# One place earlier for the copy of a round's sums on ScalarE

**Profiler page.** One profiled execution on the slowest core, in us unless ns is written; L12 is line 12 of the kernel. 1 busy time (PEld: TensorE's weight loads), 2 busy tenths in 40 slices (PEclk: granted clock), 3 DMA queues, 4 the chain that ended last, 5 costly groups with the idle time before them and its releaser, 6 DMA issues. The chain is left out here.

```text
span 839.5 us, 18177 instructions
## 1 busy us (share of the span) xinstructions
PE 754.9 (90%) x7116; PEld 253.6 (30%) x7116; DVE 718.6 (86%) x873; ACT 649.6 (77%) x1189; POOL 150.5 (18%) x222
## 2 busy tenths in 40 slices
PE   5457899999999999999999999999999999989996
PEld 3223432222222222222222222222222223345554
DVE  3457789999999999999999999999999997765556
ACT  3403459999999899989999999999999998864442
POOL 5311226340000000000000000000000250034443
PEclk9757769999999999999999999999999999999998
DMA  5422330201000000000000000000000000000001
GB/s 177 132 75 75 87 103 23 71 22 72 23 26 25 26 25 22 21 22 22 22 21 22 23 24 26 24 26 24 21 22 22 23 2 3 2 0 1 27 26 50
DMA packets 16893, 30.68 MB, mean 37 GB/s; under 512 B 4456, under 2 KB 12520, under 8 KB 16104
## 3 DMA queue, kind: packets, MB, share of 16 engines
q1 hardware_dynamic: 15688, 23.24, 8.4%
q10 hardware_dynamic: 1120, 6.29, 2.3%
HBM read 22.97 MB, written 5.77 MB: 34 GB/s over the span
## 5 line engine op out<-in xcount | busy, mean ns | idle before, releaser
L668 DVE TENSOR_REDUCE mx<-ps 128x1 f32<-128x1024 f32 x512 | 586.8, 1218 | 35.3 <-PE ps L980 35.2
L545 ACT ACTIVATE prob<-ps 128x512 f32<-128x512 f32 x1024 | 557.6, 595 | 61.4 <-PE ps L1014 50.0
L1028 PE MATMUL ps<-prob,vop 128*32 128x256 f32 x4096 | 327.9, 392 | 29.7 <-ACT acc_sb L534 29.7
L980 PE MATMUL ps<-kop,qop 48*128 48x512 f16 x1024 | 305.1, 392 | 14.0 <-DMA kop<-k_pieces 12.7
L1014 PE MATMUL ps<-qop,kop 51*128 51x512 bf16 x1024 | 311.9, 386 | 1.4 <-DVE wscale L852 0.8
L1028 PEld LDWEIGHTS ps<-prob,vop 128*32 128x32 f32 x4096 | 81.2, 108 | 234.3 <-issue 108.6
L1014 PEld LDWEIGHTS ps<-qop,kop 51*128 51x128 f16 x1024 | 61.5, 94 | 214.2 <-ACT prob L545 184.4
L393 POOL TENSOR_TENSOR mpc<-mx,zeros 128x16 bf16<-128x16 f32 x32 | 7.0, 220 | 517.1 <-DVE mx L668 517.1
L1137 PE MATMUL ps<-qop,upT 128*128 128x512 f16 x256 | 57.4, 379 | 6.6 <-DVE rest L784 6.4
L980 PEld LDWEIGHTS ps<-kop,qop 48*128 48x128 bf16 x1024 | 53.2, 94 | 25.8 <-issue 19.8
L445 POOL TENSOR_TENSOR prob<-rest,prob 128x512 f16<-128x512 f32 x32 | 37.0, 1167 | 44.5 <-ACT prob L564 44.5
(11 more groups left out here) (101 smaller groups left out, 387.0 us busy)
## 6 DMA issues: line engine op xcount, KB each, us to landing
qop<-q_pieces SPq DMA_DIRECT2D x64, 192.0 KB
q_pieces<-pcs SPq DMA_DIRECT2D x16, 192.0 KB, 3.3
fraw<-in_L_ffn_W_up ACTq DMA_DIRECT2D x2, 1024.0 KB, 8.0
xr<-in_L_attn_x SPq DMA_DIRECT2D x4, 512.0 KB, 7.6
fraw<-in_L_ffn_W_gate ACTq DMA_DIRECT2D x2, 1024.0 KB, 4.8
fraw<-in_L_ffn_W_down ACTq DMA_DIRECT2D x2, 1024.0 KB, 7.6
kop<-k_pieces SPq DMA_DIRECT2D x8, 192.0 KB
out<-kop SPq DMA_DIRECT2D x3, 512.0 KB, 2.9
```

The costliest lines, as they stand in the source:

```text
L545: nc.scalar.activation(prob[:, t % PSLOTS, :], ps[:, 4 + slot_of(t) % 3, :], ACT.Exp, scale=SCALE).then_inc(prob_done, 1)
L668: v.tensor_reduce(mx[:, c % 2, p:p + 1], ps[:, 2 * (p % 2):2 * (p % 2) + 2, :], AX.XY, ALU.max, negate=True).then_inc(max_done, 1)
L980: last = pe.matmul(ps[:, 2 * (p % 2) + half, :], qop[rows, c, j, P * st:P * (st + 1)], kop[rows, b, HG * hg + j, :], start=True, stop=True)
L1028: last = pe.matmul(ps[VW * j:VW * (j + 1), ACC, cols], vop[:, b, key_tile(t), HG * hg + j, :], prob[:, t % PSLOTS, cols], start=(group == ...
```

**Starting point.**

| what | before |
|---|---|
| time, median of 3 (lowest to highest) | 841.94 us (841.27 to 842.85) |
| time of the profiled execution | 841.34 us |
| its span | 839.5 us |
| TensorE matmul busy | 754.9 us (90%) |
| VectorE busy | 718.6 us (86%) |
| ScalarE busy | 649.6 us (77%) |
| one exponential (L545), 1024 of them | 595 ns mean |
| one reduction of a score pair (L668), 512 of them | 1218 ns mean |
| one copy of a round's sums (L534), 32 of them | 592 ns mean |

**Reference program.**

```python
scores = jnp.einsum('bsqhd,bthd->bqhst', qh, kh) * scale
probs = jax.nn.softmax(scores, axis=-1)
a_dot = jnp.einsum('bqhst,bthd->bsqhd', probs, vh)
...
out = a_dot * (1.0 - w) + a_mem * w
...
x = _layernorm(x + attention(x))
wu, wg, wd = ternary_quant(W_up), ternary_quant(W_gate), ternary_quant(W_down)
x = _layernorm(x + (jax.nn.silu(x @ wu.T) * (x @ wg.T)) @ wd.T)
```

**Patch.** ScalarE copies the sums of the round before behind the eighth exponential of a round (`t == 7`) instead of the ninth (`t == 8`); `HG` is 4. The copy of the last round, which stands behind all rounds, stays where it is.

```diff
@@ in the ScalarE program, quad(i, c), for t in range(TILES)
                     nc.scalar.activation(prob[:, t % PSLOTS, :], ps[:, 4 + slot_of(t) % 3, :], ACT.Exp,
                                          scale=SCALE).then_inc(prob_done, 1)
-                    if t == 2 * HG and not first:
+                    if t == 2 * HG - 1 and not first:
                         save_acc(*at(i, c, -1))
```

**After the run.** Faster: a run takes 2.2% less time than it did.

The kernel after takes 823.80 us (median of 5 runs, 822.23 to 824.20) against 842.50 us before (5 runs, among them the three of the table): a ratio of 0.9777, 95% interval 0.9763 to 0.9791, 18.7 us less. Predicted were 825.8 us, range 823.0 to 832.0.

What follows compares the result with a forecast made beforehand. Three engines were taken as almost level, held up each round by TensorE's wait for the copy. From 842.50 us, 31 times 0.556 us (17.2 us) less about 1 us for VectorE and the last rounds gave 825.8 us, range 823.0 to 832.0.

Steps and rivals of the forecast that it cites:

- The cause: TensorE's V products wait for ScalarE's copy of the accumulator bank in 31 rounds: 29.7 us, 0.96 us a round.
- The copy finds its input ready: In the new place the old round's last products end some 0.3 us earlier, so ScalarE should not wait.
- the term of one exponential: Copy one exponential earlier shortens TensorE's stall by 0.556 us a round; 31 rounds give 17.2 us at most.
- Three engines were said to run almost level: Where the change acts, three engines run almost level, and a wait breaks their rhythm once a round.
- VectorE as the second limit: VectorE's score-pair reductions idle 0.63 us a round; the 0.556 us gain fits, nearly without slack, some may come back.
- The ninth exponential is done in time: Moved back by a copy's slot, it should still free its bank before the score tile that reuses it.
- the strongest way to the other side: Ninth exponential, 0.48 us later, holds up the group's fourth score tile: about 845 us; slower by over 0.2% given 0.03.

**Why the prediction was right, and where a step was off.**

**The cause: right.** The prediction said that TensorE's wait for the copied accumulator bank, 0.96 us in each of 31 rounds, holds up the round. With ScalarE's order left alone and only TensorE's V products moved behind the next score tiles, so that they no longer met the copy, the kernel took 822.19 us, as little as with the change (823.80 us; the intervals of the two ratios overlap). So the 18.7 us are TensorE's shorter wait (29.7 us before, 10.3 us after), and that ScalarE lost its break of 0.56 us behind the copy was an effect of it.

**The copy finds its input ready: right.** It was said that the last products of the old round end some 0.3 us before the new place. After, only 2 of 32 copies wait, 2.3 us in all; in one round the products end at 307.09 us and the copy starts at 307.30. One place further up, behind the seventh exponential, every copy waited, 0.30 us in the round looked at, and the kernel took 826.69 us.

**The size of the gain: the term of one exponential was too small.** The prediction took an exponential as 0.556 us, the mean spacing of 21 of them, and called 17.2 us the most. The round became 0.62 us shorter. The mean mixes two spacings. In the trace before, the exponentials 7 and 8, then 8 and 9, and the ninth's score tile (L1014) stand so:

```profile
309.69 1.08 ACT L545 ACTIVATE prob<-ps 128x512 f32<-128x512 f32 x2
310.18 1.22 ACT L545 ACTIVATE prob<-ps 128x512 f32<-128x512 f32 x2
310.38 0.39 PE L1014 MATMUL ps<-qop,kop 51*128 51x512 bf16 x1
```

The three exponentials start at 309.69, 310.18 and 310.80, and the copy at 311.30. The eighth, whose score tile was waiting, follows the seventh after 0.49 us; the ninth follows after 0.62 us, since its score tile is issued (310.38) only behind the last V products of the old round. In its old place the copy stood behind that wait too. After, it follows the eighth exponential, started at 306.83, by 0.47 us. With the copy one place later than before, behind the tenth, whose score tile is early, the usual round grew by 0.50 us, not 0.62. That the time still fell into the range was in part luck: the gain of 18.7 us was 1.5 us more than what was called the most, and the range held it only because its lower end (823.0 us) lay below what 17.2 us allow (about 825 us).

**Three engines were said to run almost level: only two do.** ScalarE's exponentials behind the copy come every 0.48 us where nothing holds them, so that 32 of them and a copy would take some 16 us of a round of 18.8 (an estimate from that spacing). Level with TensorE is VectorE alone. The Trainium skill, "ScalarE: Activation LUTs", section "What ACT_TABLE_LOAD costs", states 186 ns and 0.833 ns an element where scale and bias are immediate values, with 93 ns of overlap back to back, which gives 520 ns for 512 elements as an estimate; the trace has 480 ns here, and that stands.

**VectorE as the second limit: right, but it took nothing back.** The prediction took off about 1 us for it and for the last rounds. VectorE's reductions start every 1.13 us; behind TensorE's wait the spacing was 1.85 us before and is 1.22 us after. Of 0.72 us that VectorE lost there the change took 0.63, and 0.09 us a round are left. That hardly more is left is shown by the kernel with the old place of the copy and the later V products: they lose no time to the copy, yet its round takes 18.79 us, VectorE is busy for 18.76 of them, and TensorE waits for reductions instead.

**The ninth exponential is done in time: right in this order of TensorE's work.** After, the fourth score tile of the group follows the third by 0.24 us, as two score tiles of a group do elsewhere. In two other kernels the same exponential was late, and the fourth tile's weight load waited for it: 0.26 us with the change and the later V products together, where TensorE has less work ahead of that tile, and 0.30 us with the copy behind the seventh exponential, where the copy itself was held up. Their rounds were 0.12 and 0.09 us longer than with the change alone, and the kernels took 825.66 and 826.69 us. So the hold-up that the prediction named as the strongest way to the other side exists, but this change does not meet it, and where it was met it cost some 0.1 us a round and not the whole gain.

**What to carry to other kernels.**

A wait that recurs in every round is priced by when its release comes, so ask what stands ahead of the releasing instruction in its engine's queue, with the waits of those instructions, and take their own starts and not a mean spacing. Once such a wait is short, look at once for the engine that has no idle time left in the round: here VectorE was busy for 18.76 of 18.81 us, and two further ways to shorten TensorE's wait won nothing. Next to nothing was left to win, and the exponential that they delayed cost some 0.1 us a round. A total that agrees with a theory is not its proof: lay the rounds side by side first.

**What the runs showed of the hardware that was not expected.**

With the copy behind the tenth exponential, TensorE stood 1.45 us a round (44.9 us in 31 rounds), and in four of the rounds its granted clock fell behind that wait. Six microseconds from the copy on in a usual round and in one of the four (the stretch, its length, the busy time of PE, PEld, DVE, ACT and POOL, the granted clock, DMA share and GB/s):

```profile
318.94:324.94 6.00, 5.34 (x60) 1.37 (x60) 4.88 (x5) 4.87 (x10) 0.41 (x2) 1.00 0.06 25
378.73:384.73 6.00, 5.35 (x44) 1.05 (x44) 3.46 (x4) 3.38 (x8) 0.00 (x0) 0.72 0.07 27
```

TensorE in the second of them, and once it is back:

```profile
379.38 0.94 PE L1028 MATMUL ps<-prob,vop 128*32 128x256 f32 x8 [1.44 <-ACT acc_sb L534]
380.26 0.60 PE L1014 MATMUL ps<-qop,kop 51*128 51x512 bf16 x1
...
380.66 0.63 PE L1014 MATMUL ps<-qop,kop 51*128 51x512 bf16 x1
...
384.81 0.39 PE L1014 MATMUL ps<-qop,kop 51*128 51x512 bf16 x1
...
385.05 0.38 PE L1014 MATMUL ps<-qop,kop 51*128 51x512 bf16 x1
```

Two score tiles start 0.40 us apart there and 0.24 us apart a few microseconds later; the round is 1.5 us longer. The granted clock, 0.72 on the mean of the six microseconds, mixes the two levels of 2.4 and 1.2 GHz: it was still 1.00 while TensorE stood, 0.50 from 380 to 383 us with TensorE busy throughout, and 1.00 again from there. In the kernels before and after, whose waits are shorter (0.95 and 0.33 us), the mean granted clock from 200 to 700 us was 1.00. The Trainium skill, "TensorE: Matmul & The Clock Gate", "Part 1: The HAM clock gate", says that the clock is gated by how busy TensorE has been of late; the trace agrees in that the drop came behind the longest wait. Why four rounds had it and the others, with the same wait, had not, was not tried.
